# A graph attention kernel: rows without neighbours handled beside the softmax sum instead of inside it

**Profiler page.** The page is one execution under the profiler, slowest core; times in us unless marked ns, Lnnn a source line. Parts: engine busy times, 40 slices in busy tenths (PEclk is TensorE's granted clock), DMA queues, the critical chain, the costliest instruction groups (busy, mean ns, idle before and its releaser), DMA issues.

```text
span 1865.2 us, 38861 instructions
## 1 busy us (share of the span) xinstructions
PE 1828.6 (98%) x14214; PEld 1774.1 (95%) x14214; DVE 1617.3 (87%) x2617; ACT 1255.8 (67%) x3005; POOL 685.5 (37%) x1118
## 2 busy tenths in 40 slices
PE   5899999999999999999999999999999999999998
PEld 4899999999999999999999999999999999999998
DVE  4879888898898979989798897988979799797998
ACT  4768667676676767667676676766767667676753
POOL 1433506235162441615425063350634416254000
PEclk8999999999999999999999999999999999999999
DMA  5563755657556655656647566475664756547352
GB/s 136 74 72 58 83 90 81 80 109 97 91 80 80 122 83 94 97 67 130 82 86 105 77 123 77 89 103 90 113 72 93 98 117 91 58 69 90 78 84 57
DMA packets 72126, 166.75 MB, mean 89 GB/s; under 512 B 5504, under 2 KB 51328, under 8 KB 63744
## 3 DMA queue, kind: packets, MB, share of 16 engines
q0 software_dynamic: 18288, 100.15, 45.8%
q1 hardware_dynamic: 53232, 63.58, 11.0%
q10 hardware_dynamic: 416, 0.52, 0.1%
HBM read 315.62 MB, written 16.91 MB: 178 GB/s over the span
## 4 chain that ended last, share of the span: by engine, by line
PE 80%; DVE 12%; issue 3%; POOL 3%; ACT 2%; DMA 0%; DVEq 0%; SPq 0%; ACTq 0%; POOLq 0%
PE acc L891 16%; PE acc L893 16%; PE acc L892 16%; PE ps_w L852 11%; PE acc_odd L893 5%; PE acc_odd L891 5%; PE acc_odd L892 5%; DVE g_lo L471 5%; DVE g_full L456 4%; PE ps_h L839 3%; POOL scaled L401 1%; PE acc L888 1%; DVE expy L539 1%; POOL rstd L398 1%; PE acc L927 1%
## 5 line engine op out<-in xcount | busy, mean ns | idle before, releaser
L891 PE MATMUL acc<-v_hi,g_hi 128*128 128x258 f32 x3064 | 884.3, 289 | 7.3 <-DVE g_lo L471 6.9
L893 PE MATMUL acc<-v_hi,g_lo 128*128 128x258 f32 x3064 | 867.8, 283 | 0.0
L892 PE MATMUL acc<-v_lo,g_hi 128*128 128x258 f32 x3064 | 865.5, 282 | 0.0
L471 DVE TENSOR_TENSOR g_lo<-g_full,g_hi 128x1024 fp32r<-128x1024 f32 x512 | 624.9, 1220 | 168.6 <-ACT g_hi L726 108.5
L456 DVE SCALAR_TENSOR_TENSOR g_full<-beta_b,r_col,adj_t 128x512 f32<-128x512 f32 x1008 | 729.4, 746 | 14.4 <-DMA beta_b<-beta_rows 1.1
L726 ACT ACTIVATE g_hi<-g_full 128x1024 fp32r<-128x1024 f32 x512 | 540.2, 1058 | 155.3 <-DVE g_full L456 145.3
L891 PEld LDWEIGHTS acc<-v_hi,g_hi 128*128 128x128 f32 x3064 | 579.8, 189 | 14.2 <-DVE g_lo L471 13.3
L892 PEld LDWEIGHTS acc<-v_lo,g_hi 128*128 128x128 f32 x3064 | 580.5, 189 | 0.9
L893 PEld LDWEIGHTS acc<-v_hi,g_lo 128*128 128x128 f32 x3064 | 579.2, 189 | 0.0
L687 ACT ACTIVATE wh<-ps_w 128x258 f32<-128x258 f32 x240 | 92.6, 386 | 333.1 <-PE ps_w L852 333.1
L891 PE MATMUL acc_odd<-v_hi,g_hi 128*128 128x258 f32 x1016 | 302.0, 297 | 0.0
(11 more groups left out here) (103 smaller groups left out, 1790.3 us busy)
## 6 DMA issues: line engine op xcount, KB each, us to landing
adj_t<-in_adj POOLq DMA_DIRECT2D x64, 1024.0 KB, 13.7
xres<-expy POOLq DMA_DIRECT2D x63, 512.0 KB, 5.3
xres<-in_x SPq DMA_DIRECT2D x31, 512.0 KB, 5.7
out_x<-xres SPq DMA_DIRECT2D x31, 512.0 KB, 3.6
beta_b<-beta_rows SPq DMA_DIRECT2D x16, 768.0 KB, 5.6
x_in<-in_x SPq DMA_DIRECT2D x96, 128.0 KB, 3.3
beta_b<-beta_rows SPq DMA_DIRECT2D x16, 256.0 KB, 4.0
out_x<-xres SPq DMA_DIRECT2D x4, 128.0 KB, 1.7
```

The costliest lines, as they stand in the source:

```text
L471: nc.vector.tensor_tensor(g_lo[:, s % GS, :, :], g_full[:, s % GF, :, :], g_hi[:, s % GS, :, :].bitcast(F32), ALU.subtract).then_inc(g_lo_ ...
L891: nc.tensor.matmul(bank(c, t)[:, 0:FW], hi, v_hi[:, kt, :], start=False, stop=False)
L892: nc.tensor.matmul(bank(c, t)[:, 0:FW], hi, v_lo[:, kt, :], start=False, stop=False)
L893: ins = nc.tensor.matmul(bank(c, t)[:, 0:FW], lo, v_hi[:, kt, :], start=False, stop=(kt == T - 1))
```

**Old kernel.**

| what | before |
|---|---|
| time, median of 3 runs | 1868.53 us (1866.87 to 1868.63) |
| the profiled execution: its own time; its span | 1866.97 us; 1865.2 us |
| busy share of the span: TensorE, VectorE, ScalarE, GpSimd | 98%, 87%, 67%, 37% |
| chain of work that ended last, by engine | TensorE 80%, VectorE 12%, GpSimd 3%, ScalarE 2%, waiting for nothing shown 3% |
| granted TensorE clock, mean | 0.995 |
| accumulating DMA `xres<-expy`, 63 times, issue to landing | 5.3 us median, 4.5 to 11.9 us |

**Reference program.**

```python
h = relu(layernorm(x))                            # per layer
Wh = h @ W;  f1 = Wh @ a1;  f2 = Wh @ a2
e = leaky_relu(f1[:, :, None] + f2[:, None, :], 0.2)
att = softmax(where(adj > 0, e, -9e15), axis=2)   # uniform where a row of adj is empty
x = x + att @ Wh                                  # layer 0;  layer 1: x + elu(att @ Wh)
```

**Modification.** The opening matmul of each bank goes, with `tiny_r`, `mean_r` and the VectorE remainder of `mean_r`; the first matmul of a bank now starts it. The mean is kept whole on all partitions in `mean_b`, in layer 1 after its own ELU (an Exp on ScalarE and two operations on VectorE). At step 1 after a chunk VectorE flags the rows whose sum is zero (`alone`) and adds the flag to the sum before the reciprocal. At steps 2 and 3 ScalarE writes four tiles `lone`, the mean times the flag, and at step 4 a second accumulating DMA adds them to `xres`. The scaling of the chunk moves from steps 2 and 3 to 3 and 4, the ELU from 4 and 5 to 5 and 6, and the chunk's own add from step 4 to 6 (layer 0) and from 6 to 7 (layer 1), where it waits for the landing of the second one. The tail, which adds on VectorE, gets three more operations per tile. Declarations are left out.

```diff
@@ -119,8 +117,11 @@
         ident_f = sb("ident_f", [P, P])
         ones = sb("ones", [P, P])
         hmean_b = sb("hmean_b", [P, K2, P])
-        mean_r = sb("mean_r", [P, 2, FW], F32R)
-        tiny_r = sb("tiny_r", [P, P], F32R)
+        mean_b = sb("mean_b", [P, 2, F])
+        mean_low = sb("mean_low", [P, F])
+        lone = sb("lone", [P, TC, F])
+        alone = sb("alone", [P, TC])
+        den = sb("den", [P, TC])
         raise_b = sb("raise_b", [P, 1])
         acc_sb = sb("acc_sb", [P, TC, FW])
         expy = sb("expy", [P, TC, F])
@@ -279,6 +287,10 @@
                     phase(ph)
             for ph in closing():
                 phase(ph)
+
+        def mean_turn(ph):
+
+            return sum(p % 2 == 0 and 2 <= p or p == 2 * B - 1 for p in range(ph.p + 1))
 
         def before(ph, c):
 
@@ -404,13 +416,22 @@
                 nc.gpsimd.tensor_tensor(shift[:, cols], zero[:, 0:lot], scaled[:, cols],
                                         ALU.subtract).then_inc(rstd_steps, 4 * lot - 3)
 
+            def lone_add(ph, c):
+
+                k = NC * ph.p + c
+                pool.wait_ge(lone_made, 4 * k + 4)
+                if ph.layer == 0:
+                    wait(pool, res_loaded[c], 16 * ph.graph)
+                pool.dma_start(xres[:, ph.parity, TC * c:TC * c + TC, :], lone[:, :, :],
+                               accum_op=ALU.add).then_inc(lone_added[c], 16)
+
             def chunk_add(ph, c):
 
                 if ph.layer == 0:
                     pool.wait_ge(z_made, 16 * ph.graph + 4 * c + 4)
-                    wait(pool, res_loaded[c], 16 * ph.graph)
                 else:
                     pool.wait_ge(elu_made, 16 * ph.graph + 4 * c + 4)
+                pool.wait_ge(lone_added[c], 16 * (ph.p + 1))
                 pool.dma_start(xres[:, ph.parity, TC * c:TC * c + TC, :], expy[:, :, :],
                                accum_op=ALU.add).then_inc((out_added if ph.layer else x1_added)[c], 16)
 
@@ -419,7 +440,9 @@
                     if ph.next is not None and s in TILE_AT:
                         tile_rstd(ph.next.p, TILE_AT[s])
                     late, at = before(ph, s // NQ)
-                    if late is not None and s % NQ == (6 if late.layer else 4):
+                    if late is not None and s % NQ == 4:
+                        lone_add(late, at)
+                    if late is not None and s % NQ == (7 if late.layer else 6):
                         chunk_add(late, at)
                     if s in ADJ_OWN:
                         wait(pool, g_made, COLS * ph.p + 2 * s)
@@ -514,12 +537,14 @@
                 nc.vector.tensor_tensor(v_lo[:, pair, 0:FV], wh[:, pair, 0:FV], v_hi[:, pair, 0:FV].bitcast(F32),
                                         ALU.subtract).then_inc(v_lo_made, 1)
 
-            def mean_rest(n, odd):
-
-                dve.wait_ge(mean_kept, n + 1)
+            def mean_elu(ph):
+
+                dve.wait_ge(mean_exp, mean_turn(ph))
+                nc.vector.tensor_scalar(mean_low[:], mean_low[:], 1.0, -1.0, ALU.min, ALU.add).then_inc(mean_parts, 1)
+                dve.wait_ge(mean_parts, mean_turn(ph))
                 nc.vector.scalar_tensor_tensor(
-                    out=mean_r[LOW:LOW + 1, odd, 0:F], in0=ps_h[LOW:LOW + 1, 0, 0:F], scalar=1.0 / N,
-                    in1=mean_r[LOW:LOW + 1, odd, 0:F].bitcast(F32), op0=ALU.mult, op1=ALU.subtract).then_inc(mean_low, 1)
+                    out=mean_b[:, ph.odd, :], in0=ps_h[:, 0, 0:F], scalar=1.0 / N, in1=mean_low[:],
+                    op0=ALU.mult, op1=ALU.max).then_inc(mean_made, 1)
 
             def chunk_end(ph, c, q):
 
@@ -528,9 +553,13 @@
                 j = 16 * ph.graph + 4 * c
                 if q == 1:
                     dve.wait_ge(acc_kept, 4 * k + 4)
-                    nc.vector.reciprocal(rden[:], acc_sb[:, :, F]).then_inc(rden_made, 1)
-                if q in (4, 5) and ph.layer == 1:
-                    lot = (2 * q - 8, 2 * q - 7)
+                    nc.vector.tensor_scalar(alone[:], acc_sb[:, :, F], 0.0, None, ALU.is_equal).then_inc(alone_made, 1)
+                    dve.wait_ge(alone_made, 2 * k + 1)
+                    nc.vector.tensor_tensor(den[:], alone[:], acc_sb[:, :, F], ALU.add).then_inc(alone_made, 1)
+                    dve.wait_ge(alone_made, 2 * k + 2)
+                    nc.vector.reciprocal(rden[:], den[:]).then_inc(rden_made, 1)
+                if q in (5, 6) and ph.layer == 1:
+                    lot = (2 * q - 10, 2 * q - 9)
                     dve.wait_ge(exp_made, j + lot[1] + 1)
                     both = expy[:, lot[0]:lot[0] + 2, :]
                     nc.vector.tensor_scalar(both, both, 1.0, -1.0, ALU.min, ALU.add).then_inc(low_made, 2)
@@ -578,21 +607,15 @@
                     if ph.p == 0 and s in COLUMN_AT:
                         weight_column(1, *COLUMN_AT[s])
                     if ph.next is not None:
-                        if s == SPREAD_AT + 1:
-                            mean_rest(ph.next.p, ph.next.odd)
+                        if s == SPREAD_AT + 1 and ph.next.layer == 1:
+                            mean_elu(ph.next)
                         if s >= REST_AT:
                             values_rest(ph.next.p, s - REST_AT)
 
 
             def value_constants():
                 nc.vector.memset(v_hi[:, :, F + 1:F + 2].bitcast(F32), 0.0)
-                nc.vector.memset(v_lo[:, :, F + 1:F + 2].bitcast(F32), 0.0)
-                nc.vector.memset(tiny_r[:].bitcast(F32), 0.0)
-                nc.vector.memset(mean_r[:, :, F:FW].bitcast(F32), 0.0).then_inc(vconst_made, 1)
-                dve.wait_ge(vconst_made, 1)
-                for row in (0, LOW):
-                    nc.vector.memset(tiny_r[row:row + 1, :].bitcast(F32), TINY)
-                nc.vector.memset(mean_r[0:1, :, F:F + 1].bitcast(F32), 1.0).then_inc(vconst_made, 1)
+                nc.vector.memset(v_lo[:, :, F + 1:F + 2].bitcast(F32), 0.0).then_inc(vconst_made, 1)
 
             def lead_columns(t):
                 dve.wait_ge(h_turned, t + 1)
@@ -616,7 +639,11 @@
                 tile = TC * (NC - 1) + t
                 source = bank(NC - 1, t)
                 dve.wait_ge(tail_done, i + 1)
-                nc.vector.reciprocal(rden[:, t:t + 1], source[:, F:F + 1]).then_inc(tail_rden, 1)
+                nc.vector.tensor_scalar(alone[:, t:t + 1], source[:, F:F + 1], 0.0, None, ALU.is_equal).then_inc(tail_den, 1)
+                dve.wait_ge(tail_den, 2 * i + 1)
+                nc.vector.tensor_tensor(den[:, t:t + 1], alone[:, t:t + 1], source[:, F:F + 1], ALU.add).then_inc(tail_den, 1)
+                dve.wait_ge(tail_den, 2 * i + 2)
+                nc.vector.reciprocal(rden[:, t:t + 1], den[:, t:t + 1]).then_inc(tail_rden, 1)
                 dve.wait_ge(tail_exp, i + 1)
                 nc.vector.tensor_scalar(expy[:, t, :], expy[:, t, :], 1.0, -1.0, ALU.min, ALU.add).then_inc(tail_low, 1)
                 dve.wait_ge(tail_low, i + 1)
@@ -625,7 +652,11 @@
                     op0=ALU.mult, op1=ALU.max).then_inc(tail_elu, 1)
                 dve.wait_ge(tail_elu, i + 1)
                 nc.vector.tensor_tensor(xres[:, last.parity, tile, :], xres[:, last.parity, tile, :], expy[:, t, :],
-                                        ALU.add).then_inc(tail_out, 1)
+                                        ALU.add).then_inc(tail_sum, 1)
+                dve.wait_ge(tail_sum, i + 1)
+                nc.vector.scalar_tensor_tensor(
+                    out=xres[:, last.parity, tile, :], in0=mean_b[:, last.odd, :], scalar=alone[:, t:t + 1],
+                    in1=xres[:, last.parity, tile, :], op0=ALU.mult, op1=ALU.add).then_inc(tail_out, 1)
 
             first = opening()[0]
             for t in range(T + LEAD):
@@ -649,7 +680,6 @@
             lead_broadcast()
             for i in range(2):
                 edge_weights(first, 0, i)
-            mean_rest(0, 0)
             for m in range(STEPS - REST_AT):
                 values_rest(0, m)
             program(dve, phase)
@@ -704,8 +734,12 @@
                 wait(act, beta_stored, 16 * n)
                 nc.scalar.activation(beta_r[:], ps_w[0:T, 0:P], ACT.Copy).then_inc(beta_kept, 1)
                 act.wait_ge(mean_done, n + 1)
-                nc.scalar.activation(mean_r[:, ph.odd, 0:F], ps_h[:, 0, 0:F], ACT.Copy,
-                                     scale=1.0 / N).then_inc(mean_kept, 1)
+                if ph.layer == 0:
+                    nc.scalar.activation(mean_b[:, ph.odd, :], ps_h[:, 0, 0:F], ACT.Copy,
+                                         scale=1.0 / N).then_inc(mean_made, 1)
+                else:
+                    wait(act, mean_made, n)
+                    nc.scalar.activation(mean_low[:], ps_h[:, 0, 0:F], ACT.Exp, scale=1.0 / N).then_inc(mean_exp, 1)
 
             def values_high(n, m):
                 act.wait_ge(one_made, n + 1)
@@ -744,13 +778,24 @@
                         act.wait_ge(pair_done, NQ * (k + 1))
```

(37 more changed lines are left out.)

**Predicted.** TensorE sets the time through most of a phase, VectorE where phases change behind layer 1. 27 us less 8 to 16, 4 and 1 gives a gain of 6 to 14, said 10: 1858 us, range 1842 to 1876.

**Effect.** New time over old: 0.997, so close to no change.

The changed kernel takes 1862.18 us (median of 7 runs, 1860.88 to 1862.99) beside 1868.37 us for the kernel before (7 runs, 1866.75 to 1868.7): a ratio of 0.997, 95% interval 0.9958 to 0.9981. About 6 us of the 31 us of matmul time that the change takes out came through as time. The profiled execution's span is 1860.0 us, 5.2 us shorter than before.

A forecast was written before the change was run, and what follows sets the result against it.

The forecast's parts named there:

- the second DMA: On GpSimd, adding the lone tiles: the DMA and the wait for it counted as hidden, at no cost.
- The removed matmuls: On TensorE: 256 opening matmuls at about 0.12 us, 31 us, some 27 us of it on the path.
- ScalarE's pass: Four tiles per chunk at 0.50 us: idle time mostly, but 1 to 2 us at eight phase changes, 8 to 16 us.
- The flags on VectorE: Two small operations per chunk, 0.5 us with a wait; on the path eight times, 4 us.
- The tail: At the kernel's end: grows by about 1 us.
- The strongest way to the other side: GpSimd's late layer norm factors stall ScalarE; TensorE loses some 2 us in most phases, near 1880 us; slower given 0.23.

**Why the prediction came out as it did.**

The prediction was 1858 us in a range of 1842 to 1876, faster; the kernel took 1862.18 us, faster by 6.2 us where 10 were forecast. The direction and the range held, the sum behind them did not. Several terms were mis-sized, and one step failed outright: the second DMA, the accumulating one that adds the `lone` tiles to `xres`, was counted as hidden, and it costs nearly 8 us. The kernel is faster because the removed matmuls bring 22 us and what replaces them costs about 16; the second DMA is the largest of these costs.

The profiled executions give each term, cut at the first and the last `g_lo` on VectorE (one per step of the attention: 8 in a chunk, 32 in a phase, which is one layer of one graph). All numbers are us, a row less the row above it is the price of what the row adds, and the last column is the end of the span less the last `g_lo`:

| kernel | from the first `g_lo` to the last | behind the last `g_lo` |
|---|---|---|
| before | 1796.5 | 13.1 |
| opening matmul alone removed | 1774.2 | 12.9 |
| also flags, later steps and the new tail | 1772.6 | 18.0 |
| also ScalarE's pass over the mean | 1778.3 | 18.2 |
| also the second DMA (the change) | 1786.2 | 18.1 |

- **The removed matmuls: 27 us forecast, 22 measured.** With the opening matmul alone taken out the kernel took 1844.9 us beside 1867.0 (ratio 0.9881, 0.9866 to 0.9896). The forecast left out one chunk in eight, the one behind a layer 1 phase. More chunks than that gained nothing: a layer 1 phase got 2.0 us shorter, as four matmuls in each of its four chunks make, but a layer 0 phase only 0.95, half of that, and the last phase not at all. There VectorE sets the pace: it is busy 78.97 us of 80, and was busy 78.96 of 80 before.
- **ScalarE's pass, which writes the four `lone` tiles of a chunk: 8 to 16 us forecast, 6 to 7 measured.** Leaving the pass out, in a kernel without the second DMA, took the time from 1854.1 to 1847.2 us. The size is a little under the forecast, but the place was wrong. Behind layer 1, where the 1 to 2 us were expected, the phases are equal to 0.05 us with and without it. The cost lies in the layer 1 phases, each some 0.75 us longer: in their third chunk two tiles of the pass, 0.79 us in the chain, stand before the `g_hi` at which VectorE takes the lead. The Trainium skill's page "VectorE: DVE Perf Modes", in its section on the TRN2 errata, puts a ScalarE operation from SBUF to SBUF at 224 cycles plus one per element at 1.2 GHz, an estimate of 0.40 us for 256 elements. The trace agrees for tiles in a row, of which two move the chain by 0.79 us; for one tile alone the profiler shows 0.50 us.
- **The flags on VectorE: 4 us forecast, nothing lost between the first and the last `g_lo`.** Together with the later steps of the scaling and the ELU, that stretch even became 1.6 us shorter; the two were not tried apart. In the last phase, which VectorE leads, it is 1.1 us longer (92.35 us beside 91.29), so there the flags seem to cost, and the other phases gain more than that.
- **The second DMA: hidden in the forecast, 7.4 to 7.9 us measured. This is the step that failed**, and the largest cost of the change. Without it the changed kernel takes 1854.1 us, a ratio of 0.993 (0.9915 to 0.9945) against 0.997. Nearly all of it is lost at the six places where a layer 0 phase gives way to a layer 1 phase while the rows of the next graph (`x_in`) are loaded: the first `x_in` load lands after 5.5 us instead of 3.7, and VectorE stands 7.1 us in all before it. The second DMA has itself landed by then, 1.6 to 2.0 us before that load is issued. What lies beside the load is the chunk's own add (`xres<-expy`), which waits for that landing: it is issued 1.4 us before the load instead of 3.3 without the second DMA. The wait alone is not the cause: with the same bytes sent to a tile that nobody reads, and no wait, the kernel took 1866.5 us (ratio 0.9993, 0.9984 to 1.0002). There the own add goes out earlier but takes 8.6 us at the median instead of 5.6, and lies beside the loads all the same. Loading `x_in` earlier brought back some 3 us, hardly clear of the noise, and moved the wait to `beta_b`. The Trainium skill's page "DMA: Bandwidth & Descriptors", section "Issuing engines are not separate DMA queues", says that transfers run on the same 16 DMA engines and interleave, whichever engine issued them. The trace agrees: one more DMA issued by GpSimd takes the median `x_in` load, issued by SyncE, from 3.6 us to 5.2. Why the chunk's own add takes 8.6 us when it is not held back stays open.
- **The tail: 1 us forecast, 5 measured.** The four last tiles run one behind another on VectorE and ScalarE, so what is added per tile counts four times: 2.79 us apart instead of 1.89. With the tail's old operations back the kernel took 1857.6 us, and the stretch behind the last `g_lo` was 3.4 us shorter. The other 1.6 us go with ScalarE's wait for the landing of the last chunk's own add, which goes out one step later: 0.4 us behind the last `g_lo`, where it was 2.2 us ahead of it. The wait is as long without the second DMA (6.55 us beside 6.46). No run put that step back alone.

**The strongest way to the other side** in the prediction was that GpSimd, held by the landing of the second DMA, would give the layer norm factors late and ScalarE would stand at the next tile. GpSimd did stand 109.9 us before such landings, 28 times, but ScalarE's wait for the factors went only from 22.1 to 23.8 us.

So 22 us came from the matmuls, and the replacement gave back 16 to 17 of them: by the table about 8 to the second DMA, 6 to ScalarE and 5 to the tail, less 1.6 us gained in the row with the flags and the later steps. That the forecast came within 4 us is luck: the terms that were too dear (ScalarE by some 6 us, the flags with the later steps by 5 to 6) and those that were too cheap (the DMA by 8, the tail by 4) nearly cancelled, and what was left over is about the 5 us that the matmuls brought less than forecast.

**What to carry to other kernels.**

Before a DMA is called hidden, look at what else is in flight at the few points where an engine takes up fresh data. Its own landing may matter to nobody and come early enough, and still it can push another transfer onto a load there, which then lands 2 us late, as here. Count a cost at the place where the chain changes engines, not only where the leading engine is busiest, and price it by leaving the work out: the same 0.8 us of ScalarE stood in the chain in layer 0 phases too and cost nothing there. In a tail, where engines hand one tile to each other, price every added operation by the number of tiles.

**What the runs showed that was not expected.**

The 512 KB accumulating DMA `xres<-expy` landed in 5.3 us at the median before. With a second one of the same size in the program, and no wait between them, it took 8.6 us, and the 1 MB loads of `adj_t` went from 13.7 to 15.9 us. With the wait in, as in the change, the add took 6.1 us, `adj_t` still 15.9, and the kernel was faster as a whole (1862.2 us beside 1866.5, a ratio of 0.997 beside 0.9993).

The first part of the program, up to the first `g_lo`, varied between single profiled executions from 54.5 to 57.1 us, also where the kernels do not differ in it; a difference of 1 to 2 us between two such spans is read better from the stretches behind it.
